# Gated feed-forward of the first 512 tokens: three pieces of 512 columns instead of six of 256

## The chip, the cores and the metric

The kernel runs on one core of one Trainium2 chip. The metric is the device time of one execution in microseconds (us), of which lower is better. The engines are TensorE (PE), VectorE (DVE), ScalarE (ACT), GpSimd (POOL) and SyncE (SP), which here only issues DMAs.

## The reference

```
# x: 1024 tokens x 128 features, f32
x = x + experts(layernorm(x), weights, ids)     # 8 experts, hidden 256, relu
x = x + ffn(layernorm(x), w_gate, w_up, w_down) # hidden 384
def ffn(x):
    gate = x @ (w_gate / 127).T
    up   = x @ (w_up / 127).T
    return (silu(gate) * up) @ (w_down / 127).T
```

Only the second of the two layers, the gated feed-forward, is touched by the change.

## The kernel before

Features lie on the 128 partitions and tokens along the free axis, in two halves of 512 (`half`) or four quarters of 256 (`quarter`). Each operand of a product is split in two parts, a high one (`h`, rounded to fp32r) and a low one (`l`, the rest), and each product is three matmuls into one PSUM sum: high weight by high data and low weight by high data (`by_hi`, L902 and L903), high weight by low data (`by_lo`, L906).

**The experts.** 16 steps (8 experts for each half) go ahead of the feed-forward. Of the last step the gating (`apply_gate`, L731) and the adding up are done in a left and a right 256 columns. DVE adds the left one, POOL the right one (L394). The tokens of the second half then need a second layernorm, in two groups of 256 columns, 3 and 4 (LN2 + 1 and LN2 + 2): PE turns the sum (`turn_y`, L884), DVE takes mean and variance (`layernorm_stats`, L664 to L672), POOL the reciprocal root (`reciprocal_root`, L369), DVE normalises (`normalise_tiles`, L678), PE turns back (`turn_norm`, L866), ACT writes the high part (`hi_norm`, L514) and DVE the low part (`lo_norm`, L694). The first half's layernorm is done long before, while the experts of the second half run.

**The feed-forward.** It is made of 12 pieces: 4 quarters of tokens by 3 blocks of 128 hidden units, piece k being quarter k // 3. For a piece, PE makes gate and up side by side in one PSUM bank (`gate_up`, 6 matmuls of 256 columns), ACT takes the silu (`silu`, L546), DVE multiplies by up (`multiply`, L743), ACT writes the high part of the product (`hi_prod`, L551), POOL or DVE its low part (`lo_prod`, L406 on POOL for the pieces in `BY_POOL`, L748 on DVE for the others), and PE adds the piece to its quarter's sum (`down`, 3 matmuls). Gate and up have four banks in turn; `prod` has 6 places and `sg` 4.

**The ends of the quarters.** The residual of the first two quarters lies in `scaled`: ACT copies the sum (`scale_sum`, L556), POOL adds `scaled` (`add_rest`, L412), SP stores 128 KB each. For the last two, DVE does both in one (`finish`, L756). The last quarter is finished and stored in two parts, the last of them from ACT's queue.

**Order.** The work of each engine is an order written out by hand at the end of its block; an engine that waits holds up all that stands behind it. Semaphores are counters, and a wait is for a count. In PE's order the two `turn_y` stand behind pieces 1 and 2, the first `down` behind piece 5. The fourth piece (`k == HR - 1`, L956) waits for the last gating.

```
            gate_up(0)
            gate_up(1)
            turn_y(LN2 + 1)
            gate_up(2)
            turn_y(LN2 + 2)
            gate_up(3)
            gate_up(4)
            gate_up(5)
            turn_norm(LN2 + 1)
            for k in range(3):
                down(k)
```

Of the kernel before, what the change touches and what calls it, by code (L numbers as in the profile page):

```python
# [5 lines left out]
def xattn_ffn_program(  # L6
# [49 lines left out]
    PR = 6  # L56
# [3 lines left out]
    K = QUARTERS * FC  # L60
    BY_POOL = (0, 1, 2, 3, 4, 5, 7, 9)
# [15 lines left out]
    with ExitStack() as ctx:  # L77
# [54 lines left out]
        sg = sb("sg", [P, HR, Q])  # L132
        prod = sb("prod", [P, PR, Q])
        fh = sb("fh", [P, K, Q], f32r)
        fl = sb("fl", [P, K, Q], f32r)
# [126 lines left out]

        def hi_taken(engine, k):
            engine.wait_ge(fh_ready, k + 1)
# [9 lines left out]
        @block.sync  # L274
        def _(sp):
            def load_weights_of_choices(h):
                sp.dma_start(half(cw, h), half(ctx_kt, h)).then_inc(cw_in[h], 16)

            def load_choices(h):
                sp.dma_start(half(ids, h), half(ids_kt, h)).then_inc(ids_in[h], 16)  # L280

            def load_expert(e):
                sp.dma_start(we[:, e, :], w_experts[:, e, :]).then_inc(we_in[e], 16)

            def load_part(e, i):
# [24 lines left out]
            sp.dma_start(half(xf, 1), half(x_feat, 1)).then_inc(xf_in[2], 16)  # L310

            sp.wait_ge(rows_ready, 1)
            sp.dma_start(rstd_dram[:, :], rows[:, :]).then_inc(rows_out, 16)
            sp.wait_ge(rows_out, 16)
            sp.dma_start(rstd_bc[:, :], rstd_dram.rearrange("t p -> (t p)").partition_broadcast(P)).then_inc(rstd_in, 16)
            for q in range(QUARTERS):
                if q < QUARTERS - 2:
                    sp.wait_ge(res_ready, q + 1)
                else:
                    sp.wait_ge(res_last, q - QUARTERS + 3)  # L320
                c = slice(q * Q, (q + 1) * Q if q < QUARTERS - 1 else T - Q // 2)
                sp.dma_start(out_feat[:, c], res[:, c]).then_inc(stored, 16)

            sp.wait_ge(stored, 16 * (QUARTERS + 1))

        @block.gpsimd
        def _(pool):
# [76 lines left out]
            def lo_prod(k):  # L404
                pool.wait_ge(fh_ready, k + 1)
                nc.gpsimd.tensor_tensor(fl[:, k, :], prod[:, k % PR, :], fh[:, k, :].bitcast(f32),  # L406
                                        ALU.subtract).then_inc(fl_pool_ready, 1)

            def add_rest(q):

                pool.wait_ge(sum_scaled, q + 1)
                nc.gpsimd.tensor_tensor(quarter(res, q), quarter(res, q), quarter(scaled, q),  # L412
                                        ALU.add).then_inc(res_ready, 1)
# [57 lines left out]

        @block.scalar
        def _(act):
# [68 lines left out]
            def silu(k):  # L542
                act.wait_ge(up_done, k + 1)
                if k >= HR:
                    act.wait_ge(prod_ready, k - HR + 1)
                nc.scalar.activation(sg[:, k % HR, :], up_ps[k % HR][:, 0:Q], ACT.Silu,  # L546
                                     scale=SCALE).then_inc(sg_ready, 1)

            def hi_prod(k):
                act.wait_ge(prod_ready, k + 1)  # L550
                nc.scalar.activation(fh[:, k, :], prod[:, k % PR, :], ACT.Copy).then_inc(fh_ready, 1)  # L551

            def scale_sum(q):

                act.wait_ge(down_done, FC * (q + 1))
                nc.scalar.activation(quarter(res, q), outp[q % 2][:, 0:Q], ACT.Copy,  # L556
# [75 lines left out]
            for k in range(5, 8):  # L632
                hi_prod(k)
            for k in range(9, K):
                silu(k)
                hi_prod(k - 1)
            scale_sum(1)
            hi_prod(K - 1)
# [4 lines left out]
        def _(dve):  # L643
# [95 lines left out]
            def multiply(k):  # L739
# [3 lines left out]
                nc.vector.tensor_tensor(prod[:, k % PR, :], up_ps[k % HR][:, Q:N], sg[:, k % HR, :],  # L743
                                        ALU.mult).then_inc(prod_ready, 1)

            def lo_prod(k):
                hi_taken(dve, k)
                nc.vector.tensor_tensor(fl[:, k, :], prod[:, k % PR, :], fh[:, k, :].bitcast(f32),  # L748
                                        ALU.subtract).then_inc(fl_ready, 1)

            def finish(q, parts=1):
                dve.wait_ge(down_done, FC * (q + 1))
                w = Q // parts
                for i in range(parts):
                    c = slice(q * Q + i * w, q * Q + (i + 1) * w)
                    nc.vector.scalar_tensor_tensor(out=res[:, c], in0=outp[q % 2][:, i * w:(i + 1) * w],  # L756
# [68 lines left out]
            lo_norm(LN2 + 2)  # L825
            for k in range(6, 9):
                multiply(k)
            lo_prod(6)
            multiply(9)
            multiply(10)  # L830
            lo_prod(8)
            multiply(11)
            lo_prod(10)
            lo_prod(11)
            finish(QUARTERS - 2)
            finish(QUARTERS - 1, 2)

        @block.tensor
        def _(pe):
# [112 lines left out]
            def gate_up(k):  # L952
                q, c = k // FC, k % FC
                if k == 0:
                    pe.wait_ge(w_lo, 2 * E + 3)
                if k == HR - 1:  # L956
                    pe.wait_ge(gated_ready, STEPS + 1)
                elif k < HR:
                    pe.wait_ge(hl_ready, M)
                    pe.wait_ge(mask_ready, STEPS - 1)  # L960
                else:
                    pe.wait_ge(prod_ready, k - HR + 1)

                xh, xl = (quarter(t, QUARTERS + q) for t in (nh, nl))
                blocks = [(quarter(up_ps[k % HR], b), slice((b * FC + c) * P, (b * FC + c + 1) * P))
                          for b in range(2)]
                if c == 0:
                    pe.wait_ge(nh_ready, 3 + max(1, q))
                for b, (dst, w) in enumerate(blocks):
                    by_hi(dst, wfh[:, w], wfl[:, w], xh)  # L970
                    if c == 0 and b == 0:
                        pe.wait_ge(nl_ready, 3 + max(1, q))
# [3 lines left out]
            def down(k):  # L976
                q, c = k // FC, k % FC
                if c == 0:

                    if q == 0:  # L980
                        pe.wait_ge(gated_ready, STEPS - 1)
                    elif q == 1:
                        pe.wait_ge(gated_ready, STEPS + 1)
                    else:
                        pe.wait_ge(sum_scaled, q - 1)
                w = slice((2 * FC + c) * P, (2 * FC + c + 1) * P)
                dst = outp[q % 2][:, 0:Q]
                hi_taken(pe, k)
                by_hi(dst, wfh[:, w], wfl[:, w], fh[:, k, :], start=(c == 0))
                lo_taken(pe, k)  # L990
                by_lo(dst, wfh[:, w], fl[:, k, :], stop=(c == FC - 1)).then_inc(down_done, 1)
# [109 lines left out]
```

## Time and profile before

| | |
|---|---|
| median of 3 runs | 74.02 us (73.78 to 173.38) |
| profiled execution | 74.22 us, its span 72.4 us |
| PE | 69.0 us busy, 95% of the span |
| DVE, ACT, POOL | 59.3, 50.5, 52.8 us busy |
| granted TensorE clock | 1.0 |

The span is the stretch that the trace covers; the profiled execution took 1.82 us more than it. Busy time is the time in which an engine had at least one instruction under way. Successive instructions of an engine overlap, since each has a start-up that hides behind the one ahead. A matmul row's duration is longer than the distance to the next row for that reason.

### The profile page before, as it was taken

What the parts mean: (1) busy time and instruction counts of PE and PEld (TensorE: products, weight loads), DVE (VectorE), ACT (ScalarE), POOL (GpSimd) and SP (SyncE); (2) the same over time, 40 slices, a digit from 0 to 9 for tenths busy, and PEclk for the clock granted to TensorE, in tenths of its full rate; (3) what the DMA queues carried; (4) which work ended last, traced back from release to release, by engine and by line L of the source; (5) the groups of instructions that cost most, each with busy time, mean ns of one, the idle gap of its engine ahead of it and who ended that gap; (6) DMA issues with size and microseconds to landing.
All of it is one profiled execution on the core that took longest, in us unless ns stands there. A gap on an engine that the chain in (4) does not pass through costs nothing.

```text
span 72.4 us, 1252 instructions
## 1 busy us (share of the span) xinstructions
PE 69.0 (95%) x353; PEld 56.4 (78%) x353; DVE 59.3 (82%) x139; ACT 50.5 (70%) x110; POOL 52.8 (73%) x64
## 2 busy tenths in 40 slices
PE   5999999999999999999999999999999999999950
PEld 2359687886888888877888888878888999999940
DVE  0033599999999999999987999999987989859770
ACT  0734999599699868988865375498863476989700
POOL 5155549819999977899988584899997389948710
DMA  0889799993000000000051000000000000002024
GB/s 3 274 270 289 210 333 369 341 412 142 0 0 0 0 5 9 5 0 0 1 102 43 0 0 0 5 9 0 0 0 0 0 0 0 0 11 71 0 81 136
DMA packets 3902, 5.65 MB, mean 78 GB/s; under 512 B 436, under 2 KB 2104, under 8 KB 3896
## 3 DMA queue, kind: packets, MB, share of 16 engines
q1 hardware_dynamic: 3464, 5.25, 22.0%
q10 hardware_dynamic: 432, 0.33, 1.5%
q8 instruction: 3, 0.05, 0.3%
q14 instruction: 3, 0.02, 0.1%
HBM read 5.05 MB, written 0.53 MB: 77 GB/s over the span
## 4 chain that ended last, share of the span: by engine, by line
PE 95%; DVE 0%; DVEq 0%; issue 0%
PE outp L906 12%; PE outp L902 12%; PE hid L902 12%; PE hid L906 12%; PE hid L903 12%; PE outp L903 12%; PE gate_ps L898 5%; PE outp L843 4%; PE gate_ps L848 2%; PE tr_ps L866 2%; PE tr_ps L848 1%; PE chl_ps L902 1%; PE chl_ps L903 1%; PE chl_ps L906 1%; PE hid L913 1%; PE tr_ps L884 1%
## 5 line engine op out<-in xcount | busy, mean ns | idle before, releaser
L540 ACT ACTIVATE hh<-hid 128x512 fp32r<-128x512 f32 x31 | 18.5, 597 | 7.9 <-PE hid L906 6.5
L720 DVE SCALAR_TENSOR_TENSOR hl<-hid,hh 128x512 fp32r<-128x512 f32 x31 | 21.0, 679 | 2.4 <-ACT hh L540 2.3
L394 POOL TENSOR_TENSOR acc<-acc,gated 128x512 f32<-128x512 f32 (+1 forms) x14 | 17.3, 1235 | 4.2 <-DVE gated L731 4.0
L906 PE MATMUL outp<-hl,weh 128*128 128x512 f32 x32 | 12.7, 396 | 0.0
L902 PE MATMUL outp<-hh,weh 128*128 128x512 f32 x32 | 12.7, 395 | 0.0
L903 PE MATMUL outp<-hh,wel 128*128 128x512 f32 x32 | 12.5, 391 | 0.0
L902 PE MATMUL hid<-nh,weh 128*128 128x512 f32 x29 | 11.7, 403 | 0.0
L906 PE MATMUL hid<-nl,weh 128*128 128x512 f32 x29 | 11.4, 393 | 0.0
L903 PE MATMUL hid<-nh,wel 128*128 128x512 f32 x29 | 11.3, 390 | 0.0
L731 DVE TENSOR_TENSOR gated<-outp,gbc 128x512 f32<-128x512 f32 (+1 forms) x16 | 10.3, 646 | 0.7 <-PE outp L906 0.7
L534 ACT ACTIVATE gbc<-gate_ps 128x512 f32<-128x512 f32 x16 | 9.5, 592 | 1.4 <-PE gate_ps L898 1.4
L713 DVE SCALAR_TENSOR_TENSOR msk<-ids,chl_ps 128x512 fp32r<-128x512 int32 x15 | 10.0, 673 | 0.0
L331 POOL TENSOR_TENSOR wel<-we,weh 128x256 fp32r<-128x256 f32 x6 | 4.4, 735 | 5.2 <-ACT weh L520 2.7
L336 POOL TENSOR_TENSOR wel<-we,weh 128x512 fp32r<-128x512 f32 x5 | 6.5, 1299 | 1.8 <-ACT weh L476 1.8
L906 PEld LDWEIGHTS outp<-hl,weh 128*128 128x128 f32 x32 | 6.0, 188 | 1.7 <-DVE hl L720 0.3
L902 PEld LDWEIGHTS outp<-hh,weh 128*128 128x128 f32 x32 | 6.0, 188 | 1.7 <-issue 0.3
L406 POOL TENSOR_TENSOR fl<-prod,fh 128x256 fp32r<-128x256 f32 x8 | 6.1, 784 | 1.4 <-ACT fh L551 1.2
L903 PEld LDWEIGHTS outp<-hh,wel 128*128 128x128 f32 x32 | 6.0, 188 | 1.3
L902 PEld LDWEIGHTS hid<-nh,weh 128*128 128x128 f32 x29 | 5.4, 188 | 1.3 <-DVE hl L720 0.3
L898 PE MATMUL gate_ps<-msk,ones 128*128 128x512 f32 x16 | 6.4, 401 | 0.0
L906 PEld LDWEIGHTS hid<-nl,weh 128*128 128x128 f32 x29 | 5.4, 188 | 1.2
L903 PEld LDWEIGHTS hid<-nh,wel 128*128 128x128 f32 x29 | 5.5, 189 | 0.9
(112 smaller groups left out, 150.7 us busy)
## 6 DMA issues: line engine op xcount, KB each, us to landing
we<-w_experts SPq DMA_DIRECT2D x5, 256.0 KB, 6.3
wf<-w_ffn SPq DMA_DIRECT2D x1, 576.0 KB, 8.0
we<-w_experts SPq DMA_DIRECT2D x4, 128.0 KB, 3.8
cw<-ctx_kt SPq DMA_DIRECT2D x2, 256.0 KB, 5.5
ids<-ids_kt SPq DMA_DIRECT2D x2, 256.0 KB, 6.4
xt<-x_tok SPq DMA_DIRECT2D x2, 256.0 KB, 6.0
out_feat<-res SPq DMA_DIRECT2D x3, 128.0 KB, 1.7
xf<-x_feat SPq DMA_DIRECT2D x2, 128.0 KB, 2.7
```

The costliest lines, as they stand in the source:

```text
L336: nc.gpsimd.tensor_tensor(wel[:, e, :], we[:, e, :], weh[:, e, :].bitcast(f32), ALU.subtract).then_inc(w_lo, 2)
L394: nc.gpsimd.tensor_tensor(a, before, gated[:, n % 2, c], ALU.add).then_inc(acc_done, 1)
L406: nc.gpsimd.tensor_tensor(fl[:, k, :], prod[:, k % PR, :], fh[:, k, :].bitcast(f32), ALU.subtract).then_inc(fl_pool_ready, 1)
L534: nc.scalar.activation(gbc[:, n % 2, :], gate_ps[:, :], ACT.Copy).then_inc(gbc_ready, 1)
L540: nc.scalar.activation(hh[:, m % HR, :], hid_bank(m)[:, :], ACT.Relu).then_inc(hh_ready, 1)
L713: nc.vector.scalar_tensor_tensor(out=msk[:, n % MR, :], in0=half(ids, h), scalar=float(n % E), in1=chl_ps[:, :], op0=ALU.is_equal, op1=ALU ...
L720: nc.vector.scalar_tensor_tensor(out=hl[:, m % HR, :], in0=hid_bank(m)[:, :], scalar=0.0, in1=hh[:, m % HR, :].bitcast(f32), op0=ALU.max, ...
L731: nc.vector.tensor_tensor(dst, step_sum(n, c), gbc[:, n % 2, c], ALU.mult).then_inc(gated_ready, 1)
L898: nc.tensor.matmul(gate_ps[:, :], ones[:, :], msk[:, n % MR, :], start=True, stop=True).then_inc(gate_done, 1)
L902: nc.tensor.matmul(dst, wh, xh, start=start, stop=False)
L903: nc.tensor.matmul(dst, wl, xh, start=False, stop=False)
L906: return nc.tensor.matmul(dst, wh, xl, start=False, stop=stop)
```

## The change

The first half (512 tokens) is made in 3 pieces of 512 columns, where each piece's gate and up take a bank each (a pair of banks for a piece). The second half stays in 6 pieces of 256 columns, so K is 9 instead of 12. The list `AFTER` says for how many finished multiplications a piece's gate and up wait; pieces 0 and 1 wait for none. The last gating is no longer waited for at the fourth piece, and `down` of piece 3 (the first of the third quarter of tokens) waits for the left half of it only. `prod` has 4 places of 512 columns, `sg` 3. `scale_sum` and `add_rest` run once, on 512 columns, and one store of 256 KB takes the place of two of 128 KB. The orders of all four engines are written anew.

```
-    PR = 6
+    PR = 4
+    SR = 3
...
-    K = QUARTERS * FC
-    BY_POOL = (0, 1, 2, 3, 4, 5, 7, 9)
+    PIECES = [(slice(0, N), c) for c in range(FC)] + [
+        (slice(q * Q, (q + 1) * Q), c) for q in range(2, QUARTERS) for c in range(FC)]
+    K = len(PIECES)
+    AFTER = [0, 0, 1, 2, 2, 3, 3, 4, 5]
+    BY_POOL = (0, 1, 2, 3, 5)
...
+        def gate_and_up(k):
+            if k < FC:
+                return up_ps[2 * (k % 2)][:, :], up_ps[2 * (k % 2) + 1][:, :]
+            b = up_ps[(k - 1) % len(up_ps)]
+            return b[:, 0:Q], b[:, Q:N]
...
 SP
-            for q in range(QUARTERS):
-                if q < QUARTERS - 2:
-                    sp.wait_ge(res_ready, q + 1)
+            for r in range(3):
+                if r == 0:
+                    sp.wait_ge(res_ready, 1)
...
 POOL
             accumulate(STEPS - 1, slice(Q, N))
+            reciprocal_root(LN2 + 1)
             lo_prod(0)
-            reciprocal_root(LN2 + 1)
+            reciprocal_root(LN2 + 2)
             lo_prod(1)
             lo_prod(2)
-            reciprocal_root(LN2 + 2)
             lo_prod(3)
-            lo_prod(4)
-            add_rest(0)
-            for k in (5, 7, 9):
-                lo_prod(k)
-            add_rest(1)
+            lo_prod(5)
+            add_rest()
...
 ACT
             silu(0)
+            silu(1)
             hi_prod(0)
-            silu(1)
+            hi_norm(LN2 + 1)
+            hi_prod(1)
             silu(2)
-            hi_prod(1)
             silu(3)
+            hi_norm(LN2 + 2)
+            silu(4)
             hi_prod(2)
-            silu(4)
-            hi_norm(LN2 + 1)
             hi_prod(3)
             silu(5)
+            silu(6)
             hi_prod(4)
-            silu(6)
-            scale_sum(0)
-            hi_norm(LN2 + 2)
+            hi_prod(5)
             silu(7)
+            hi_prod(6)
+            scale_sum()
             silu(8)
...
+            hi_prod(7)
+            hi_prod(8)
...
 DVE
             apply_gate(STEPS - 1, right)
+            layernorm_stats(LN2 + 1)
             multiply(0)
-            layernorm_stats(LN2 + 1)
+            normalise_tiles(LN2 + 1)
             multiply(1)
+            layernorm_stats(LN2 + 2)
+            lo_norm(LN2 + 1)
+            normalise_tiles(LN2 + 2)
             multiply(2)
-            normalise_tiles(LN2 + 1)
-            layernorm_stats(LN2 + 2)
             multiply(3)
-            lo_norm(LN2 + 1)
+            lo_norm(LN2 + 2)
             multiply(4)
-            normalise_tiles(LN2 + 2)
             multiply(5)
-            lo_norm(LN2 + 2)
...
+            multiply(6)
+            lo_prod(4)
+            multiply(7)
             lo_prod(6)
...
+            multiply(8)
+            lo_prod(7)
             lo_prod(8)
...
+            finish(1)
+            finish(2, 2)
...
 PE
             def gate_up(k):
...
-                if k == HR - 1:
-                    pe.wait_ge(gated_ready, STEPS + 1)
...
+                if AFTER[k]:
+                    pe.wait_ge(prod_ready, AFTER[k])
...
             gate_up(0)
+            turn_y(LN2 + 1)
             gate_up(1)
-            turn_y(LN2 + 1)
+            turn_y(LN2 + 2)
             gate_up(2)
-            turn_y(LN2 + 2)
+            turn_norm(LN2 + 1)
+            down(0)
             gate_up(3)
             gate_up(4)
+            turn_norm(LN2 + 2)
+            down(1)
             gate_up(5)
-            turn_norm(LN2 + 1)
-            for k in range(3):
-                down(k)
             gate_up(6)
             gate_up(7)
-            turn_norm(LN2 + 2)
+            down(2)
             gate_up(8)
-            down(3)
-            gate_up(9)
-            gate_up(10)
-            down(4)
-            gate_up(11)
-            for k in range(5, K):
+            for k in range(3, K):
                 down(k)
```

## Rows read from the trace of the kernel before

**Rows 1.** The page: engines' busy time, and who makes up the chain.

```profile
PE 69.0 (95%) x353; PEld 56.4 (78%) x353; DVE 59.3 (82%) x139; ACT 50.5 (70%) x110; POOL 52.8 (73%) x64
...
PE 95%; DVE 0%; DVEq 0%; issue 0%
```

**Rows 2.** Timeline of PE: start, duration, engine, line, operation, out<-in, count.

```profile
51.99 0.39 PE L903 MATMUL hid<-nh,wel 128*128 128x512 f32 x1
...
55.48 0.39 PE L906 MATMUL outp<-hl,weh 128*128 128x512 f32 x1
55.70 0.28 PE L902 MATMUL hid<-nh,wfh 128*128 128x256 f32 x1
...
57.14 0.38 PE L884 MATMUL tr_ps<-ident,acc 128*128 128x128 f32 x2
...
69.50 0.30 PE L906 MATMUL outp<-fl,wfh 128*128 128x256 f32 x1
```

**Rows 3.** The chain in order of time: start, share taken by the piece.

```profile
60.73 0.22 PE tr_ps L866 x2
```

**Rows 4.** Timeline, one of the few waits of PE, early in the span.

```profile
7.79 0.69 DVE L720 SCALAR_TENSOR_TENSOR hl<-hid,hh 128x512 fp32r<-128x512 f32 x1 [1.12 <-ACT hh L540]
...
8.53 0.50 PE L906 MATMUL outp<-hl,weh 128*128 128x512 f32 x1
...
8.87 0.40 PE L902 MATMUL tr_ps<-nh,weh 128*128 128x512 f32 x1
```

**Rows 5.** Timeline of DVE around the second layernorm of the second half.

```profile
56.77 0.42 DVE L731 TENSOR_TENSOR gated<-outp,gbc 128x256 f32<-128x256 f32 x1
...
57.56 0.49 DVE L664 BATCH_NORM_STATS2 stats<-tr_ps 128x6 f32<-128x128 f32 x2
...
58.30 0.50 DVE L672 TENSOR_SCALAR veps<-mv 128x2 f32<-128x2 f32 x1
...
59.63 0.73 DVE L678 TENSOR_SCALAR xn<-tr_ps,mv,rstd 128x128 f32<-128x128 f32 x2 [0.17 <-POOL rstd L369]
...
61.01 0.17 DVE L672 TENSOR_SCALAR veps<-mv 128x2 f32<-128x2 f32 x1
```

**Rows 6.** Groups by form: count | busy us, mean ns | idle before them.

```profile
L731 DVE TENSOR_TENSOR gated<-outp,gbc 128x512 f32<-128x512 f32 x14 | 9.5, 678 | 0.3 <-PE outp L906 0.3
...
L394 POOL TENSOR_TENSOR acc<-acc,gated 128x512 f32<-128x512 f32 x12 | 15.6, 1299 | 2.6 <-DVE gated L731 2.4
...
L369 POOL TENSOR_TENSOR rstd<-veps,neg_half 128x2 f32<-128x2 f32 x2 | 1.4, 702 | 0.3 <-DVE veps L672 0.2
...
L540 ACT ACTIVATE hh<-hid 128x512 fp32r<-128x512 f32 x31 | 18.5, 597 | 7.9 <-PE hid L906 6.5 <-PE hid L917 0.8
...
L551 ACT ACTIVATE fh<-prod 128x256 fp32r<-128x256 f32 x12 | 4.8, 414 | 1.2 <-DVE prod L743 1.2
...
L546 ACT ACTIVATE sg<-hid 128x256 f32<-128x256 f32 x9 | 3.4, 375 | 1.2 <-PE hid L906 1.1
```

**Rows 7.** Timeline of ACT, three high parts in a row.

```profile
64.70 1.02 ACT L551 ACTIVATE fh<-prod 128x256 fp32r<-128x256 f32 x3
```

**Rows 8.** Timelines of DVE and POOL, where low parts meet POOL's work.

```profile
58.05 0.73 POOL L406 TENSOR_TENSOR fl<-prod,fh 128x256 fp32r<-128x256 f32 x1
...
68.06 0.41 DVE L748 TENSOR_TENSOR fl<-prod,fh 128x256 fp32r<-128x256 f32 x1
...
68.34 0.73 POOL L412 TENSOR_TENSOR res<-res,scaled 128x256 f32<-128x256 f32 x1 [0.34 <-ACT res L556]
68.63 0.73 DVE L748 TENSOR_TENSOR fl<-prod,fh 128x256 fp32r<-128x256 f32 x1 [0.15 <-ACT fh L551]
```

**Rows 9.** The stores: SP's timeline, issue to landing, and the last stretch.

```profile
69.11 1.42 SPq L322 DMA_DIRECT2D out_feat<-res  x3
...
DMA to landing us min/median/max: 1.7/1.7/1.7
...
69.80:72.40 2.60, 0.00 (x0) 0.00 (x0) 0.49 (x2) 0.00 (x0) 0.00 (x0) 1.00 0.49 151
```

More of the change, by code:

```diff
@@ L131, in xattn_ffn_program @@
         hl = sb("hl", [P, HR, N], f32r)
[L132 to L135, printed above, removed]
+        sg = sb("sg", [P, SR, N])
+        prod = sb("prod", [P, PR, N])
+        fh = sb("fh", [P, FC * T], f32r)
+        fl = sb("fl", [P, FC * T], f32r)
         res = sb("res", [P, T])
@@ L261, in ffn_block, with width, piece, result_sum @@
             return slice(b * FC * P, (b + 1) * FC * P)
+        def width(k):
+            return PIECES[k][0].stop - PIECES[k][0].start
+        def gate_and_up(k):
[3 more added lines that the diff above has]
+            return b[:, 0:Q], b[:, Q:N]
+        def piece(t, k):
+            c = FC * N + (k - FC) * Q if k >= FC else k * N
+            return t[:, c:c + width(k)]
+        def result_sum(r):
+            return outp[r % 2][:, 0:N if r == 0 else Q]
+        def result_cols(r):
+            return PIECES[FC * r][0]
         def hi_taken(engine, k):
@@ L405, in lo_prod, with add_rest @@
                 pool.wait_ge(fh_ready, k + 1)
-                nc.gpsimd.tensor_tensor(fl[:, k, :], prod[:, k % PR, :], fh[:, k, :].bitcast(f32),
+                nc.gpsimd.tensor_tensor(piece(fl, k), prod[:, k % PR, 0:width(k)], piece(fh, k).bitcast(f32),
                                         ALU.subtract).then_inc(fl_pool_ready, 1)
[L409 to L413, printed above, removed]
+            def add_rest():
+                pool.wait_ge(sum_scaled, 1)
+                nc.gpsimd.tensor_tensor(half(res, 0), half(res, 0), scaled[:, :], ALU.add).then_inc(res_ready, 1)
             nc.gpsimd.memset(centre[:, :], -1.0 / P).then_inc(zeroed, 1)
@@ L543, in silu @@
                 act.wait_ge(up_done, k + 1)
-                if k >= HR:
-                    act.wait_ge(prod_ready, k - HR + 1)
-                nc.scalar.activation(sg[:, k % HR, :], up_ps[k % HR][:, 0:Q], ACT.Silu,
+                if k >= SR:
+                    act.wait_ge(prod_ready, k - SR + 1)
+                nc.scalar.activation(sg[:, k % SR, 0:width(k)], gate_and_up(k)[0], ACT.Silu,
                                      scale=SCALE).then_inc(sg_ready, 1)
@@ L550, in hi_prod, with scale_sum @@
                 act.wait_ge(prod_ready, k + 1)
[L551 to L556, printed above, removed]
+                nc.scalar.activation(piece(fh, k), prod[:, k % PR, 0:width(k)], ACT.Copy).then_inc(fh_ready, 1)
+            def scale_sum():
+                act.wait_ge(down_done, FC)
+                nc.scalar.activation(half(res, 0), result_sum(0), ACT.Copy,
                                      scale=SCALE * SCALE).then_inc(sum_scaled, 1)
@@ L747, in lo_prod, with finish @@
                 hi_taken(dve, k)
-                nc.vector.tensor_tensor(fl[:, k, :], prod[:, k % PR, :], fh[:, k, :].bitcast(f32),
+                nc.vector.tensor_tensor(piece(fl, k), prod[:, k % PR, 0:width(k)], piece(fh, k).bitcast(f32),
                                         ALU.subtract).then_inc(fl_ready, 1)
-            def finish(q, parts=1):
-                dve.wait_ge(down_done, FC * (q + 1))
+            def finish(r, parts=1):
+                dve.wait_ge(down_done, FC * (r + 1))
                 w = Q // parts
                 for i in range(parts):
-                    c = slice(q * Q + i * w, q * Q + (i + 1) * w)
-                    nc.vector.scalar_tensor_tensor(out=res[:, c], in0=outp[q % 2][:, i * w:(i + 1) * w],
+                    c = slice(result_cols(r).start + i * w, result_cols(r).start + (i + 1) * w)
+                    nc.vector.scalar_tensor_tensor(out=res[:, c], in0=result_sum(r)[:, i * w:(i + 1) * w],
                                                    scalar=SCALE * SCALE, in1=acc[:, c],
@@ L952, in gate_up @@
             def gate_up(k):
-                q, c = k // FC, k % FC
+                cols, c = PIECES[k]
+                r = k // FC
                 if k == 0:
                     pe.wait_ge(w_lo, 2 * E + 3)
-                if k == HR - 1:
-                    pe.wait_ge(gated_ready, STEPS + 1)
-                elif k < HR:
                     pe.wait_ge(hl_ready, M)
                     pe.wait_ge(mask_ready, STEPS - 1)
[L961 to L966, printed above, removed]
+                if AFTER[k]:
+                    pe.wait_ge(prod_ready, AFTER[k])
+                xh, xl = (t[:, T + cols.start:T + cols.stop] for t in (nh, nl))
                 if c == 0:
-                    pe.wait_ge(nh_ready, 3 + max(1, q))
-                for b, (dst, w) in enumerate(blocks):
+                    pe.wait_ge(nh_ready, 4 + r)
+                for b, dst in enumerate(gate_and_up(k)):
+                    w = slice((b * FC + c) * P, (b * FC + c + 1) * P)
                     by_hi(dst, wfh[:, w], wfl[:, w], xh)
                     if c == 0 and b == 0:
-                        pe.wait_ge(nl_ready, 3 + max(1, q))
+                        pe.wait_ge(nl_ready, 4 + r)
                     last = by_lo(dst, wfh[:, w], xl)
@@ L976, in down @@
             def down(k):
[L977 to L985, printed above, removed]
+                c = PIECES[k][1]
+                r = k // FC
+                if k == 0:
+                    pe.wait_ge(gated_ready, STEPS - 1)
+                if k == FC:
+                    pe.wait_ge(gated_ready, STEPS)
+                if k == 2 * FC:
+                    pe.wait_ge(sum_scaled, 1)
                 w = slice((2 * FC + c) * P, (2 * FC + c + 1) * P)
-                dst = outp[q % 2][:, 0:Q]
                 hi_taken(pe, k)
-                by_hi(dst, wfh[:, w], wfl[:, w], fh[:, k, :], start=(c == 0))
+                by_hi(result_sum(r), wfh[:, w], wfl[:, w], piece(fh, k), start=(c == 0))
                 lo_taken(pe, k)
-                by_lo(dst, wfh[:, w], fl[:, k, :], stop=(c == FC - 1)).then_inc(down_done, 1)
+                by_lo(result_sum(r), wfh[:, w], piece(fl, k), stop=(c == FC - 1)).then_inc(down_done, 1)
             warm_up()
```

26 lines of the change are left out of this document (6 added, 20 removed).

## The prediction

> **What bounds the kernel now.** I read the page first, for who is busy and who makes up the chain of waits: PE is, with 95% of both [rows 1]. A lower share would have sent me to the releaser of its waits; here the question is only what PE issues and whether the change leaves it fed. The timeline of PE answers the first. From 55.70, where the feed-forward begins, to the last matmul at 69.50 there is no gap that matters: 12 matmuls of 256 columns in the 1.44 us up to 57.14 are 0.120 us each, and the 16 of 512 columns that start from 51.99 to 55.48 (15 distances) are 0.233 us each [rows 2]. A pair of turned tiles takes 0.22 [rows 3]. The feed-forward has 12 x 9 = 108 matmuls and four such pairs: 12.96 + 0.88 = 13.84, against 69.50 + 0.12 - 55.70 = 13.92 in the trace. So PE waits for 0.08 in all. From the last matmul's end at 69.80 to the span's end is another 2.60 us of finishing and storing [rows 2].
>
> **What the change does to PE's own work.** 54 matmuls of 256 become 27 of 512: 6.48 us become 6.29, a gain of 0.19. That is all that it can win there. The wait for the last gating is free today: the gating ends at 57.19 [rows 5], and the fourth piece stands behind some 2.6 us of PE's work. Giving it up gains nothing. The 0.08 of waits today is counted as gone, since the transposes move.
>
> **Whether PE stays fed.** The cover changes more than the work. Before, PE had six pieces of gate and up to issue ahead of the first `down`; now it has three longer ones, and each result comes later, since a piece is released only when all its 512 columns are done. I walked the new orders by hand. Durations at 512 columns: DVE 0.68 from a like multiply, POOL 1.30, silu 0.60 from the relu of that size, high part 0.60 + (0.414 - 0.375) = 0.64 [rows 6]. Successive ACT operations overlap by about 0.1 (three of 0.414 take 1.02 [rows 7]); those of DVE by 0.08 (variance 58.30 to 58.80 [rows 5], next multiply at 58.72). No row has silu at 512 columns: it lies between 0.38 (the row of 256) and twice that, 0.75; I take the relu's since it has the shape and source. A release costs more than its date: a low part ended at 8.48, the waiting matmul began at 8.53, and the next came 0.34 behind it instead of 0.23 [rows 4]. So a PE wait ends 0.16 after DVE's or ACT's result; I take 0.22 for POOL's, seen in no wait here as clean as that one (bounds 0.05 and 0.3).
>
> *Piece 2 (first stall).* Piece 0 issues 55.70 to 57.10, its last matmul ends 57.27 (0.40 from 56.87), silu to 57.91. `turn_y` of group 3 follows at 57.10 (57.14 today), so DVE's statistics start at 57.52 and its variance at 58.26; POOL is free, so that takes 0.17 as at 61.01 [rows 5]. Only then comes multiply 0, 58.34 to 59.02: DVE is now behind the statistics with what piece 2 waits for. PE has piece 1 (57.32 to 58.72) and the second `turn_y`, to 58.94. It restarts at 59.18: **0.24 us**. Behind piece 2 stands all of PE's order. Bounds: 0.1 if multiply 0 starts 0.1 earlier, 0.4 if silu needs 0.75 and the restart 0.3.
>
> *Low part of piece 0 (second stall).* ACT: silu 1 at 58.93, then high part 0 to 60.04. POOL has taken the reciprocal root of group 3 (0.70 [rows 6]) by then, so its low part runs 60.12 to 61.42. PE issues piece 2 to 60.58, `turn_norm` to 60.80, two matmuls of `down(0)` to 61.26 and restarts at 61.64: **0.37 us**. Today that low part takes 0.73, from 58.05 [rows 8], and PE needs it past 60.9. Bounds: 0.2 and 0.5.
>
> *The middle.* The rest of the layernorm comes in time: reciprocal root of group 4 to 62.2, group 3's low part to 61.9 (needed 62.1, the smallest margin), group 4's to 64.6 (needed 65.2); POOL's low parts 1 and 2 at 63.5 and 66.3, needed 64.0 and 66.8. Multiply 6 waits for low part 2, since `prod` has 4 places: 66.4 instead of 66.3, hidden. Piece 8 issues 67.07 to 67.79. Cost 0, the cover being 0.2 us or more.
>
> *The tail (third stall).* Silu 8 runs to 68.37, high part 7 to 68.68, so DVE would start low part 7 at 68.74. But ACT's `scale_sum` now stands ahead of silu 8 and ends at 68.00, and POOL then adds 512 columns, 68.1 to 69.45. What that does to DVE's low part stands in the trace of before: one alone takes 0.41, the one issued at 68.63 took 0.73 and ended 0.29 after POOL's operation, which ran to 69.07; the variance of two numbers took 0.50, to 58.80, while POOL's subtraction ran to 58.78, and 0.17 elsewhere [rows 5, 8]. The two exclude one another when DVE reads SBUF alone. The Trainium skill says it as a rule (SBUF — State Buffer, Who interferes with whom): a DVE instruction with two SBUF inputs contends with a GpSimd instruction that reads SBUF, whoever is first holds the shared ports for the whole instruction, and the other blocks. By the rule alone low part 7 would need its whole 0.41 after POOL and the sum be 0.12 us longer; the row has 0.29. Low part 7 thus ends at 69.75 and low part 8 at 70.05. PE issues `down(3)` to `down(6)` until 69.22, two matmuls of `down(7)` until 69.46, and restarts at 69.91: **0.45 us**. Low part 8 then is in time (70.05, needed 70.27). In today's order the same meeting hides: its low part ended at 69.36, PE needed it at 69.50, and POOL's addition was only 0.73 long. Bounds: 0 (POOL done before) and 0.6.
>
> *The end.* Finishing the third quarter stands behind low part 8 and fits ahead of PE's end. The last two finishing operations and stores are as today, so 2.60 us stay. The one store of 256 KB goes out near 69.5 in place of one of 128 KB at 69.11 [rows 9]; the last store is issued some 1.5 us later. I take 0, as stores land 1.7 us after issue whether or not others are under way.
>
> **The sum.** -0.19 - 0.08 + 0.24 + 0.37 + 0.45 = +0.79. The profiled execution took 74.22, which gives 75.0; the median of the runs lies 0.2 below it, hence **74.8 us** forecast, 1% slower. That is inside the 2% within which a measurement of this kernel counts as no change. The lower ends (0.1, 0.2, 0) give 74.05, the upper (0.4, 0.5, 0.6) 75.25.
>
> **Rivals.**
> 1. *The tail's meeting costs nothing*: POOL's addition is over, or PE arrives late enough. Then +0.34, 74.4. For it: all dates behind the first stall carry its error. Against: between the end of `scale_sum` and low part 7 lie only a silu and a high part on ACT, some 0.75 us, against 1.30 of POOL.
> 2. *PE stays fed*: DVE and ACT come earlier than walked; the 0.27 is won, 73.75. For it: PE has lost next to nothing so far. Against: the order of DVE puts 0.8 us of statistics ahead of multiply 0, and POOL's 1.30 is steady over 12 operations [rows 6].
> 3. *The merged store is the end's bound.* At 69.5 none of the first half is stored, where today a quarter had left long before: 128 KB more in the last stretch. At that stretch's 151 GB/s [rows 9] they cost 0.85, and with the forecast's 0.79 the time is 75.65, slower. It decides only if the queue is still moving the first store when the last is issued, about 71.0; at a landing of 1.7 us plus 0.85 it would land near 72.1, so its data overlap the two stores behind it. Against: 151 is an average over a stretch with waits in it, and the engines were busy for 0.49 of it.
> 4. *The change does less than it says*: were matmul issue per column the same at both sizes there would be no 0.19. The two distances exclude that.
>
> **Chances.** Forecast 0.55 (its own range 74.45 to 75.25), rival 1 0.25, rival 2 0.08, rival 3 0.10, anything else 0.02. From 74.0 to 75.5 leaves out most of rivals 2 and 3, 0.17. Faster by over 2% needs 72.5, which the 0.27 does not reach: 0.02. Slower by over 2% begins at 75.5: rival 3 and the forecast's far end, 0.11. The rest, 0.87, is no change.
>
> **What would show each step.** PE's matmuls of 512 in the feed-forward 0.233 apart; a gap ahead of the first matmul of the third piece that ends after multiply 0; a gap ahead of the third matmul of the first `down`, released by POOL's L406 line; DVE's second last low part near 0.7 to 1.0 us long, ending 0.3 after POOL's one addition of about 1.3; the last matmul near 70.3; the first store landed before the last is issued. The prediction is wrong if PE shows no gaps (rival 2), if the span grows behind PE's last matmul (rival 3), or if the middle has gaps, at group 3's low part first.

## The result, and the profile after

The changed kernel takes 74.33 us in the median of 17 runs (73.76 to 98.88), the one before 73.88 in 17 runs (73.4 to 173.38). The ratio is 1.0049 with an interval of [1.0025, 1.0073]: slower by 0.36 us, within [0.18, 0.54]. The ratio leaves out executions in a slower state, such as the two longest here (98.88, at a granted clock of 0.67, and 173.38), and is taken of the others; the medians of all are 0.45 apart. The forecast was slower by 0.79. The sign held. The size did not: it is less than half of what was forecast.

The spans mislead here: after it is 72.3 us, 0.1 less than before, though the kernel is slower. In the trace of after the feed-forward begins at 55.08, before at 55.70 [rows 2], and 0.58 of that 0.62 is there from the first microseconds: the first matmul on `hh`, after the first inputs have arrived, starts at 7.42 here and at 8.00 before. That date lies between 7.29 and 8.23 in the 14 traces of this study, and goes with no edit. So all traces are compared by the **feed-forward's own length**, from the start of its first matmul to the start of its last: 69.50 - 55.70 = 13.80 before [rows 2], 69.34 - 55.08 = 14.26 after, 0.46 longer. From the last matmul's start to the span's end it is 2.90 before and 2.96 after.

The timeline of PE after: start, duration, engine, line, operation, out<-in, count.

```profile
55.08 0.39 PE L920 MATMUL hid<-nh,wfh 128*128 128x512 f32 x1
...
56.22 0.39 PE L924 MATMUL hid<-nl,wfh 128*128 128x512 f32 x1
...
58.06 0.38 PE L902 MATMUL gate_ps<-ident,acc 128*128 128x128 f32 x2
58.43 0.50 PE L920 MATMUL hid<-nh,wfh 128*128 128x512 f32 x1
58.77 0.39 PE L921 MATMUL hid<-nh,wfl 128*128 128x512 f32 x1
...
60.38 0.40 PE L921 MATMUL outp<-fh,wfl 128*128 128x512 f32 x1
60.78 0.50 PE L924 MATMUL outp<-fl,wfh 128*128 128x512 f32 x1
61.12 0.28 PE L920 MATMUL chl_ps<-nh,wfh 128*128 128x256 f32 x1
...
68.59 0.28 PE L921 MATMUL outp<-fh,wfl 128*128 128x256 f32 x1
68.89 0.39 PE L924 MATMUL outp<-fl,wfh 128*128 128x256 f32 x1
69.11 0.28 PE L920 MATMUL outp<-fh,wfh 128*128 128x256 f32 x1
...
69.34 0.28 PE L924 MATMUL outp<-fl,wfh 128*128 128x256 f32 x1
```

The first two rows are the first and last of six matmuls, 0.228 us apart. The three waits that were forecast are there, at the three places named. Two show in the length of their row (0.50 at 60.78, 0.39 at 68.89); the row at 58.43 stands behind transposes, where 0.48 is the usual length, and its wait shows in the dates alone. A wait's cost is read from the start of the matmul behind it. The pair of transposes at 58.06 takes 0.22, so the next could begin at 58.28; the one behind it begins at 58.77, which is 0.23 after 58.54: 0.26 us lost. In the same way 61.12 - 0.23 - (60.38 + 0.23) = 0.28, and 69.11 - 0.12 - (68.59 + 0.12) = 0.28.

Who was late is in the timelines of DVE and POOL:

```profile
57.61 0.17 DVE L692 TENSOR_SCALAR veps<-mv 128x2 f32<-128x2 f32 x1
57.69 0.68 DVE L763 TENSOR_TENSOR prod<-hid,sg 128x512 f32<-128x512 f32 x1
...
67.99 0.84 DVE L768 TENSOR_TENSOR fl<-prod,fh 128x256 fp32r<-128x256 f32 x1
```

```profile
59.45 1.28 POOL L435 TENSOR_TENSOR fl<-prod,fh 128x512 fp32r<-128x512 f32 x1 [0.88 <-ACT fh L575]
...
67.24 1.31 POOL L440 TENSOR_TENSOR res<-res,scaled 128x512 f32<-128x512 f32 x1
```

The first multiplication ends at 58.37, right behind the statistics; piece 2 goes on 0.06 later. POOL's low part 0 ends at 60.73; the matmul that reads it starts at 60.78. POOL's one addition runs to 68.55, and DVE's low part 7, issued in the midst of it at 67.99, takes 0.84 and ends at 68.83, 0.28 after POOL. That is the pattern of [rows 8], where it was 0.29.

### The profile page after: what moved, and what is told of

Same layout as the page of the kernel before. It is cut to its first block, busy times and chain, and to the rows that moved or that the text cites. A ratio compares the mean times of both kernels' runs of the same rounds, so it can differ in the third digit from the quotient of the medians.

```text
span 72.3 us, 1176 instructions
## 1 busy us (share of the span) xinstructions
PE 68.8 (95%) x326; PEld 54.3 (75%) x326; DVE 59.1 (82%) x136; ACT 49.5 (69%) x103; POOL 51.8 (72%) x60
## 4 chain that ended last, share of the span: by engine, by line
PE 95%; DVE 0%; DVEq 0%; issue 0%
PE outp L924 13%; PE hid L920 12%; PE outp L920 12%; PE hid L924 12%; PE hid L921 12%; PE outp L921 12%; PE gate_ps L916 5%; PE outp L861 4%; PE tr_ps L884 2%; PE tr_ps L866 1%; PE chl_ps L924 1%; PE chl_ps L921 1%; PE chl_ps L920 1%; PE hid L931 1%; PE tr_ps L902 1%; PE hid L935 1%
## 5 line engine op out<-in xcount | busy, mean ns | idle before, releaser
L435 POOL TENSOR_TENSOR fl<-prod,fh 128x512 fp32r<-128x512 f32 (+1 forms) x5 | 5.5, 1110 | 2.3 <-ACT fh L575 2.3
```

Source lines behind the costliest of these rows:

```text
L435: nc.gpsimd.tensor_tensor(piece(fl, k), prod[:, k % PR, 0:width(k)], piece(fh, k).bitcast(f32), ALU.subtract).then_inc(fl_pool_ready, 1)
```

## The experiments

All ratios are to the kernel before, run beside them. FF is the feed-forward's length as above.

| kernel | FF, us | ratio [95% interval] |
|---|---|---|
| before | 13.80 | 1 |
| changed | 14.26 | 1.0049 [1.0025, 1.0073] |
| changed, again | 14.28 | 1.0049 [1.0023, 1.0075] |
| no addition | 13.99 | 1.0026 [0.9996, 1.0057] |
| piece 2 in other banks | 14.27 | 1.0076 [1.0035, 1.0116] |
| first `down` without low part | 14.24 | 1.0077 [1.0043, 1.0112] |
| the three together | 13.85 | 1.0026 [0.9996, 1.0056] |
| multiply 0 first | 15.15 | 1.0194 [1.0151, 1.0238] |
| DVE finishes the first half | 13.99 | 1.0118 [1.0075, 1.0162] |
| the same, again | 14.00 | 1.0065 [1.0031, 1.01] |
| the same, other banks | 13.98 | 1.0104 [1.0068, 1.014] |
| the same, woven | 14.02 | 1.0161 [1.0126, 1.0197] |
| two stores | 14.29 | 1.0078 [1.0045, 1.0111] |
| DVE finishes, two stores | 13.99 | 1.0053 [1.0026, 1.0079] |

The two pairs of traces of one kernel agree in FF to 0.02 us (14.26 and 14.28, 13.99 and 14.00). The ratios move by a few tenths of a per cent that no trace explains, so where the two differ, FF carries the reading of PE's waits. It says nothing of what comes behind the last matmul.

### Taking POOL's addition away

The first half is stored without its residual.

```
 SP
-                    sp.wait_ge(res_ready, 1)
+                    sp.wait_ge(sum_scaled, 1)
 POOL
             lo_prod(5)
-            add_rest()
```

> The changed kernel, with POOL's one addition of the first half's residual left out (the first half is stored as ACT copies it, so its output lacks x and the experts). Theory A, read from the trace of after: the addition holds DVE's low part 7 back, and that costs PE 0.28 us ahead of the last matmul but three; without it low part 7 takes about 0.41, the third gap of PE is gone, and the feed-forward (first of its matmuls to last) takes 13.98 us in place of 14.26. By the prediction's own size of that term it would be 13.81. Rival B: the gap has another cause (ACT's high part 7 or PE's own order), low part 7 shortens but PE still waits at that matmul; then 14.2. Timed: 0.3 us (0.4%) faster than the changed kernel, so 1.001 of before.

FF is 13.99, as theory A had it (13.98). Low part 7 is back at its normal length, in the timeline of DVE of this run, and no matmul near the end is late:

```profile
68.45 0.42 DVE L767 TENSOR_TENSOR fl<-prod,fh 128x256 fp32r<-128x256 f32 x1
69.02 0.42 DVE L767 TENSOR_TENSOR fl<-prod,fh 128x256 fp32r<-128x256 f32 x1 [0.15 <-ACT fh L574]
```

So the third wait is the meeting of POOL's addition with DVE's low part, and it is worth 0.27 us. The rule that the prediction drew from the Trainium skill (SBUF — State Buffer, Who interferes with whom) is what happens here in kind: 0.84 with the addition under way, 0.42 without. In size the row of before was the better guide: 0.28 after POOL's end, not the whole 0.41.

### Piece 2 in other banks

```
+            if k == 2:
+                return up_ps[0][:, :], outp[1][:, :]
...
-    AFTER = [0, 0, 1, 2, 2, 3, 3, 4, 5]
+    AFTER = [0, 0, 0, 2, 2, 3, 3, 4, 5]
...
+                if k == 2:
+                    pe.wait_ge(sg_ready, 1)
                 for b, dst in enumerate(gate_and_up(k)):
+                    if k == 2 and b == 1:
+                        pe.wait_ge(gated_ready, STEPS + 1)
```

> The changed kernel, with piece 2's gate and up in other banks: gate in the bank that the first silu has read (PE waits for that silu), up in the experts' second sum bank (PE waits for the last gating), so that piece 2 no longer waits for the first multiplication. Computes the whole result. Theory A: the first two gaps are one wait seen twice, since the low part of piece 0 (ready at 60.73 in the trace of after) comes from DVE, ACT and POOL alone, whatever PE does before; the first gap (0.26) goes, the second grows from 0.28 to 0.54, feed-forward 14.26 as before, ratio to before 1.005. Rival B: the terms add, as the prediction's sum has them; feed-forward 14.0, ratio 1.001.

Theory A again. The first wait is gone, and the second has grown by as much:

```profile
58.23 0.48 PE L922 MATMUL hid<-nh,wfh 128*128 128x512 f32 x1
...
60.16 0.40 PE L923 MATMUL outp<-fh,wfl 128*128 128x512 f32 x1
60.82 0.50 PE L926 MATMUL outp<-fl,wfh 128*128 128x512 f32 x1 [0.26 <-POOL fl L437]
61.16 0.28 PE L922 MATMUL chl_ps<-nh,wfh 128*128 128x256 f32 x1
```

The wait is 61.16 - 0.23 - (60.16 + 0.23) = 0.54, which is 0.26 + 0.28, and FF is 14.27. The two waits of the front are one: PE cannot pass the first `down` before POOL's low part 0, and its date does not depend on when piece 2 was issued: the matmul that reads it starts 5.71 after the feed-forward's start (60.82 - 55.11), in the changed kernel 5.70. So the first wait costs nothing as long as the second is there.

### The first `down` without its low part

```
-                lo_taken(pe, k)
-                by_lo(result_sum(r), wfh[:, w], piece(fl, k), stop=(c == FC - 1)).then_inc(down_done, 1)
+                if k > 0:
+                    lo_taken(pe, k)
+                by_lo(result_sum(r), wfh[:, w], piece(fl if k else fh, k), stop=(c == FC - 1)).then_inc(down_done, 1)
```

> The changed kernel, with the third matmul of the first down reading the high part of piece 0 again in place of its low part, and not waiting for it (a small part of the first block's product is wrong; POOL's subtraction is still done). Both theories: the second gap (0.28) goes. Theory A (everything behind it has a cover of 0.2 us or more): feed-forward 13.98, and the wait is gone for good or comes back in part at the third gap, since low part 7 is set by POOL's addition whose start follows down of piece 2 on PE. If it comes back in full there, PE's third gap stays near 0.28 and 13.98 holds; rival B: the middle has less cover than I think, the second transposes (normalised at 62.30, turned at 62.56 in the trace of after) are reached 0.28 sooner and wait, feed-forward 14.2 with a new gap ahead of them.

A miss for both theories as written: the time is rival B's, the place is not. The kernel takes the high part of piece 0 where its low part belongs, so its result is wrong. The second wait goes, and FF still is 14.24. In the timeline of PE small waits stand in its place, at the first matmul of piece 3 and at its low one (0.39 long instead of 0.28); the wait at the end stays:

```profile
61.66 0.36 PE L920 MATMUL chl_ps<-nh,wfh 128*128 128x256 f32 x1
61.85 0.28 PE L921 MATMUL chl_ps<-nh,wfl 128*128 128x256 f32 x1
62.02 0.39 PE L924 MATMUL chl_ps<-nl,wfh 128*128 128x256 f32 x1
```

The two are worth 61.85 - 0.12 - (61.16 + 0.46) = 0.11 and 62.24 - 0.12 - (61.85 + 0.12) = 0.15, where 62.24 is the start of the next matmul: 0.26 of the 0.28 is given back. Piece 3 is the first of the second half, and waits for group 3's layernorm: its high part (ACT) and its low part (DVE, 61.54 to 61.96). That is rival B's mechanism, at the first group's split parts and not at the second group's transposes.

### All three together

The three edits above in one kernel, with a wrong result for the same reasons.

> All three edits at once: no addition of the first half's residual, piece 2 in other banks, and the first down not waiting for its low part. This leaves PE without the three waits. Theory A: what remains is the pure effect of 27 matmuls of 512 in place of 54 of 256; feed-forward 14.26 - 0.82 = 13.44 us against 13.80 before, 0.36 us faster than before (ratio 0.995). Prediction's size for it: 0.27 faster, 13.53. Rival B: the middle's cover runs out once PE arrives 0.54 sooner (second transposes need the normalised tiles of 62.30, which PE would want at 62.0), and a gap of 0.2 to 0.4 appears there: 13.75, ratio 0.999 to 1.0.

```profile
60.90 0.35 PE L921 MATMUL chl_ps<-nh,wfh 128*128 128x256 f32 x1
61.09 0.28 PE L922 MATMUL chl_ps<-nh,wfl 128*128 128x256 f32 x1
61.45 0.39 PE L925 MATMUL chl_ps<-nl,wfh 128*128 128x256 f32 x1
61.68 0.28 PE L921 MATMUL chl_ps<-nh,wfh 128*128 128x256 f32 x1
```

FF is 13.85, 0.41 less than after and not the 0.82 that the three waits add up to. The rest has turned into this one: before piece 3's low matmul PE loses 61.68 - 0.12 - (61.09 + 0.12) = 0.35, and 0.10 at its first one. DVE's low part of group 3 runs 60.99 to 61.40 in this trace and is on the chain. It could not come sooner where it stands: DVE has multiply 1 and the statistics of group 4 ahead of it. Without that 0.45, FF would be 13.40, against 13.80 less 0.08 of waits before. So the wider matmuls alone are worth about 0.3 us, an estimate from these sums, since no kernel here ran without waits. Theory A's 13.44 missed; rival B's 13.75 is near, but its wait is at piece 3 and not at the second transposes.

### The first multiplication ahead of the statistics

```
+            multiply(0)
             layernorm_stats(LN2 + 1)
-            multiply(0)
```

> The changed kernel with DVE's first multiplication ahead of the statistics of group 3, as before the change. Silu 0 ends at 57.25 in the trace of after, so multiply 0 would run 57.29 to 57.97 instead of 57.69 to 58.37, and the statistics start at 57.9 instead of 56.87. Theory A: the first gap goes, piece 2 starts 0.26 sooner, but group 3's normalised tiles come 1.0 later (60.3 instead of 59.33), and with them the first transposes, and POOL's low part 0 stands behind the reciprocal root that waits for them: PE loses 0.7 to 1.1 us ahead of the first transposes and piece 3; feed-forward 14.7 to 15.1, ratio 1.012 to 1.017. Rival B (PE waits most for the multiplication, as the prediction's first term has it alone): 14.0.

FF is 15.15 and the ratio 1.0194, at and a little over the upper ends of theory A. Two waits appear where it put them, at the first transposes and at piece 3:

```profile
61.23 0.44 PE L884 MATMUL tr_ps<-ident,xn 128*128 128x128 f32 x2 [0.59 <-DVE xn L698]
...
62.97 0.39 PE L924 MATMUL chl_ps<-nl,wfh 128*128 128x256 f32 x1 [0.27 <-DVE nl L714]
```

The order that the change chose for DVE is thus much the better one for pieces of this size, though it makes piece 2 wait. Both multiplication and layernorm are due in the same microsecond.

### DVE finishes the first half

```
-    BY_POOL = (0, 1, 2, 3, 5)
+    BY_POOL = (0, 1, 2, 3, 5, 6)
 POOL
             lo_prod(5)
-            add_rest()
+            lo_prod(6)
 ACT
-            scale_sum()
             silu(8)
 DVE
             multiply(7)
-            lo_prod(6)
+            finish_first()
             multiply(8)
+            def finish_first():
+                dve.wait_ge(down_done, FC)
+                nc.vector.scalar_tensor_tensor(out=half(res, 0), in0=result_sum(0), scalar=SCALE * SCALE,
+                                               in1=scaled[:, :], op0=ALU.mult, op1=ALU.add).then_inc(res_ready, 1)
 PE
-                    pe.wait_ge(sum_scaled, 1)
+                    pe.wait_ge(res_ready, 1)
```

> The changed kernel with a whole result and another tail: DVE finishes the first half itself, scale and residual in one operation from PSUM (0.68 us), between multiply 7 and multiply 8; ACT's copy and POOL's addition are gone, and POOL takes low part 6 from DVE. Theory A: POOL is idle when low part 7 is issued, so it takes 0.41, the third gap is gone as without the addition, feed-forward 13.99 as there, and the first store leaves about 1 us earlier than in the changed kernel. Ratio to before about 1.001 to 1.003. Rival B: DVE's 0.68 delays multiply 8 and low part 8 takes the place of the gap, 0.1 to 0.3, ahead of the last matmul: 14.1 to 14.3.

> That tail and piece 2 in other banks. Theory A (the first two gaps are one wait): no change against the other tail alone, 13.99, with one gap of 0.54 ahead of the third matmul of the first down. Rival B: with the tail free, something of the 0.26 comes through: 13.8.

The part on PE went as theory A had it: FF 13.99, the third wait is gone with the whole result kept, and other banks for piece 2 bring nothing more (13.98); both rivals are out. The time did not follow: 1.0118 and 1.0104. The view of the DMAs shows something new, the 256 KB store landing late (last number, us from issue to landing):

```profile
out_feat<-res SPq DMA_DIRECT2D x1, 256.0 KB, 3.4
out_feat<-res SPq DMA_DIRECT2D x1, 128.0 KB, 1.9
```

After has 2.0 and 1.7 there. From the last matmul's start to the span's end it is 72.7 - 69.59 = 3.11 here and 72.6 - 68.97 = 3.63 with the other banks, against 2.96.

### Weaving PE's order

The last kernel (DVE finishes, piece 2 in other banks), with piece 3's first two matmuls ahead of the first `down`'s low one, and the second transposes inside the second `down`:

```
-            down(0)
-            gate_up(3)
+            down(0, 0)          # two matmuls by the high part
+            gate_up_high(3)     # two matmuls of the gate
+            down(0, 1)          # the matmul by the low part
+            gate_up_rest(3)
             gate_up(4)
-            turn_norm(LN2 + 2)
-            down(1)
+            down(1, 0)
+            turn_norm(LN2 + 2)
+            down(1, 1)
```

> The same, and PE's order woven: the first down's low matmul stands behind the first two matmuls of piece 3, and the second transposes behind the first two matmuls of down 1, so that PE has work while it waits for POOL's low part 0. Theory A: piece 3's first two matmuls need the high part of group 3, which is there at about the same date as the low part 0 (60.72 and 60.73 in the trace of after), so only a little is won, 0.1 to 0.2: feed-forward 13.8 to 13.9, equal to before. Rival B: the 0.54 of wait is filled wholly: 13.45 and 0.995 of before. Rival C: the low part of group 3 (61.17) holds PE as it did with all three waits taken away; then nothing is won, 13.99.

Nothing is won, FF 14.02, the number of rival C. The wait is the one that theory A named, only not short: PE now loses 61.26 - 0.12 - (60.57 + 0.23) = 0.34 (61.26 is the start of the next matmul) for the high part of group 3, which ACT writes until 60.92:

```profile
60.57 0.40 PE L927 MATMUL outp<-fh,wfl 128*128 128x512 f32 x1
61.06 0.36 PE L926 MATMUL chl_ps<-nh,wfh 128*128 128x256 f32 x1
```

The low part of group 3 (DVE until 61.53), which the rival named, costs only a little on top. Here too the stores land late (256 KB 3.1, the last ones 2.0 and 2.4), and 3.67 us pass behind the last matmul's start; the ratio is 1.0161.

### The store

```
+                if r == 0:
+                    sp.dma_start(out_feat[:, 0:Q], res[:, 0:Q]).then_inc(stored, 16)
+                    c = slice(Q, N)
```

> The changed kernel once more, as the yardstick for the three beside it on one chip. Feed-forward (first matmul of its pieces to the last) 14.26 us with three gaps as in the trace of after, ratio to before 1.003 to 1.007, the 256 KB store landing 2.0 us after issue.

> The changed kernel with the one store of the first half undone: two of 128 KB, issued one behind the other once POOL's addition is done. Theory A: the one store costs nothing of note (the trace of after has 2.96 us from the last matmul's start to the span's end, before 2.90), so the ratio is that of the changed kernel beside it within 0.2%. Rival B (the prediction's third): the size of the store bounds the end, and two come out apart from one by more than 0.3 us.

> The kernel dve_first once more. Its feed-forward was 0.27 us shorter than the changed kernel's and its time still longer, with the 256 KB store landing 3.4 us after issue where 2.0 is seen in the others. Theory A (it belongs to the kernel): again about 1.01 of before, with a landing over 3 us. Rival B (it belonged to that chip or those executions): landing 2.0 and ratio 1.001 to 1.004.

> The same with two stores of 128 KB in place of the one. Theory A (a large store that begins near 68 us is what lands late and holds the last ones up): landings near 1.7 us, ratio 1.001 to 1.004, equal to before within the interval. Rival B (something else in these executions slows every store, whatever its size): landings stay long and the ratio near 1.01.

In the changed kernel the one store costs nothing: with two the ratio is 1.0078 beside 1.0049, and the intervals overlap; the two land 1.7 and 1.8 after issue against 2.0, and from the last matmul's start to the span's end it is 2.95 with two stores, 2.96 and 2.91 in the two traces with one. That the two come out 0.29% apart is more than the 0.2% expected, in favour of the single store, and within the noise. The prediction's third rival is out.

The late landing belongs to the kernels in which DVE finishes: 3.4 again, on another chip, with a ratio of 1.0065 this time. Two stores of 128 KB do not cure it. The first lands 2.0 after issue, the second, issued at 67.85, 3.2 after; all of that trace's stores together:

```profile
DMA to landing us min/median/max: 1.7/2.0/3.2
```

So theory A fails, the size of the store is not what makes it late, and the ratio of 1.0053 [1.0026, 1.0079] lies inside the interval of 1.0065 [1.0031, 1.01]. Nor is it the early date: without the addition the 256 KB store is issued at 67.66, with all three edits at 67.37, as early as here, and it lands in 2.0. What the five traces with a late landing have in common is a third packet of 16 KB in a queue of instructions, while the first half is being stored. In that of DVE finishing the first half (store issued at 68.00) it starts at 68.8; this is the queue's line for 68 to 69 us: packets, MB, share of the 16 DMA engines.

```profile
q8 instruction: 1, 0.02, 8.5%
```

In the other four it starts at 69.1, 68.1, 69.7 and 68.2, in each case 0.3 to 1.5 us behind the issue of the store that lands late. The eight other traces of the new order have no such packet behind 62 us. The kernel before has one at 65.7, when its first store (issued at 64.27, landed in 1.7) had 0.3 us left. So an instruction fetch that falls into the store is the likely cause, but it is not shown: in the same five kernels, and only there, DVE writes the first half in one operation, and nothing was run that separates the two. Nor is it shown where all of the 1.0118 of this kernel's first series went, with an FF only 0.19 over before's and an end only 0.21 longer.

No version of these beats the kernel before.

## Why the prediction was right and wrong, point by point

Dates here are counted from the start of the feed-forward, so that the two traces can be laid over each other.

| term | forecast | measured in the trace |
|---|---|---|
| 27 matmuls of 512 for 54 of 256 | -0.19 | -0.28 |
| waits of before gone | -0.08 | -0.08 |
| wait for multiply 0 | +0.24 | +0.26 |
| wait for low part 0 | +0.37 | +0.28 |
| wait for low part 7 | +0.45 | +0.28 |
| the end | 0 | +0.06 |
| sum | +0.79 | +0.52 |

The first measured term is what the others leave of FF's 0.46: 0.46 + 0.08 - 0.26 - 0.28 - 0.28. The sum measured by timing is 0.36 [0.18, 0.54]; the traces' 0.46 of FF and 0.06 of the end, 0.52, lie inside it. No term explains the 0.16 between the two. What failed in the prediction are the sizes of three terms, the wait for low part 7 above all; together they are 0.35 too dear, and 0.06 at the end and 0.02 at multiply 0 work the other way.

**The mechanism of each wait was right.** All three waits stand where the text put them, released by whom it named; there is no fourth in the changed kernel. The wait given up for the last gating was free: the gating had ended at 57.19 [rows 5], and the fourth piece began at 58.34. Low part 7 meets POOL's addition. The end is 0.06 longer with the merged store, where 0 was taken. One sign did not come: the merged store was to land before the last store is issued; it was issued at 68.58 and landed at 70.6, the last was issued at 70.2. Two stores in its place end no sooner (2.95).

**The matmul term was undersized by 0.09.** The step "the 16 of 512 columns that start from 51.99 to 55.48 are 0.233 us each" took one stretch for the kernel. It was the slowest that there is: over the eleven stretches of 4 us from 12 to 56 the mean distance of before is 0.228 to 0.233, on average 0.230, and the last one, which I took, is the 0.233. The six matmuls of the first piece after are 0.228 apart, and over the whole feed-forward after it is 0.230 (18 distances), which makes the term -0.27. A saving that is the small difference of two large products (54 x 0.120 and 27 x 0.23) needs the distance to a thousandth, and I read it at one place.

**The wait for low part 0 was 0.09 too long.** Low part 0 came at 5.65 after the feed-forward's start instead of 5.72, and PE restarted 0.16 after it as [rows 4] has it for DVE, not 0.22 as I took for POOL. The choice without a row was the wrong one of the two.

**The wait for low part 7 was 0.17 too long, the largest miss.** Its steps carried the errors ahead of them: POOL's addition ended at 13.47 instead of 13.75. ACT's copy of the sum had ended at 12.09 instead of 12.30, since `down` of piece 2 came earlier (less waited for, matmuls closer together), and from the copy's end to the addition's end it took 1.38, where I had 1.45 (68.00 to 69.45): the addition started 0.07 behind the copy (67.17, 67.24) and not 0.1, and it took 1.31, where my dates give it 1.35. The late side moved by 0.28 (13.75 to 13.47) and PE's arrival only by 0.13 (13.76 to 13.63). The bounds (0 to 0.6) held it.

**The first two waits are one, which the sum hides.** Their sizes may be added, since the second was walked from the date at which PE restarts behind the first. Their bounds may not, as in the 74.05 and 75.25: where multiply 0 alone comes later, the first wait grows and the second shrinks, since high part 0 also stands behind silu 1, which ended later (58.86 after, multiply 0 58.37). The experiment with other banks shows it: 0.54 until POOL's low part 0, of which piece 2's wait is only the first sight. "Cost 0, the cover being 0.2 us or more" for the middle was right for the changed kernel; the smallest margin named there, group 3's low part, is indeed what comes next as soon as 0.28 are taken away.

**Rival 2 took no account of what stands behind the waits.** PE fed was to give 73.75 (0.27 faster). With all three waits taken out the ratio is 1.0026 [0.9996, 1.0056] and FF 13.85, not 13.53: another chain stands right behind them, so even then PE is not fed.

## What to carry to other kernels

Wider pieces save a little at each matmul, but they release their results later. Where a layernorm or another chain is due on the same engines in that time, look first for how much ready work the matrix engine has left. Here it had nearly as much as before ahead of the first `down`, 4.72 us (60.06 - 55.08, less the wait of 0.26) against 5.00 (60.70 - 55.70), but the low part that this `down` reads came 5.65 us after the feed-forward's start instead of 3.08 (58.05 + 0.73 - 55.70 [rows 8]). Count waits on one chain once, as the date of what comes last minus the date at which the engine could take it; taking one of them away only shows the next. And compare traces by the length of the stretch that the edit touches, not by the span.

## What the runs showed of the hardware

- The start of this kernel varies by 0.94 us between executions (7.29 to 8.23 for the same matmul in 14 traces), while the feed-forward repeats to 0.02 us in two traces of one kernel (two kernels were traced twice).
- A DVE subtraction with both inputs in SBUF that is issued while POOL works ends 0.28 to 0.29 us after POOL's operation (after and before), where it takes 0.41 to 0.42 alone. So 0.13 of it has been done by then or runs beside POOL's end.
- A PE wait ends 0.05 to 0.06 us after the result and costs 0.10 to 0.11 more in the matmul behind it, the same for DVE and POOL (58.37 and 58.43, 60.73 and 60.78 in the changed kernel). Behind ACT's high part of group 3 the matmul starts 0.14 to 0.15 after the result: 61.51 and 61.66 with the first `down` lacking its low part, 60.76 and 60.90 with all three edits, 60.92 and 61.06 woven. The prediction took the same 0.16 in all for DVE and ACT, which held for DVE.
- A store of 256 KB landed 2.0 us after issue in seven traces and 3.1 to 3.4 in the four in which DVE had written it in one operation; cut in two, one of the stores of 128 KB took 3.2 there. In these five traces, and in none of the others with the new order, a 16 KB packet of a queue of instructions falls into the store. The cause is not shown.
